# The seventh half batch goes through ordered rows: eighteen units and eight dense pieces in place of sixteen and sixteen

**Profile.** The page is one execution under the profiler, slowest core; times in us unless marked ns, Lnnn a source line. Parts: engine busy times, 40 slices in busy tenths (PEclk is TensorE's granted clock), DMA queues, the critical chain, the costliest instruction groups (busy, mean ns, idle before and its releaser), DMA issues.

```text
span 701.3 us, 12864 instructions
## 1 busy us (share of the span) xinstructions
PE 653.2 (93%) x4759; PEld 292.0 (42%) x4759; DVE 313.2 (45%) x999; ACT 547.8 (78%) x640; POOL 274.9 (39%) x259
## 2 busy tenths in 40 slices
PE   4787999999999999999999999999999998899982
PEld 2322333333333333333333333333334987675651
DVE  2552423444344343734433453345343352465783
ACT  2666899999999999899999999999998433252342
POOL 0809552450560145047005634512552105637611
PEclk9999999999999999999999999999999999899997
DMA  5336997445267335525633586322445689632121
GB/s 160 117 123 196 385 395 256 158 158 166 92 212 237 112 131 194 167 91 196 196 106 122 200 277 186 104 83 101 157 148 185 191 262 293 204 92 70 39 64 38
DMA packets 73253, 116.83 MB, mean 167 GB/s; under 512 B 6561, under 2 KB 48993, under 8 KB 73185
## 3 DMA queue, kind: packets, MB, share of 16 engines
q1 hardware_dynamic: 54656, 102.06, 43.6%
q10 hardware_dynamic: 15456, 7.59, 3.7%
q0 software_dynamic: 3072, 6.30, 2.9%
HBM read 68.73 MB, written 48.76 MB: 168 GB/s over the span
## 4 chain that ended last, share of the span: by engine, by line
PE 72%; DMA 7%; DVE 5%; SPq 4%; ACT 4%; POOL 4%; issue 3%; ACTq 0%; POOLq 0%; DVEq 0%
PE ps L946 27%; PE ps L930 18%; PE ps L1071 6%; PE ps L872 4%; ACT probs L794 4%; DMA queries<-stack_dram 3%; PE ps L1066 3%; DMA stack_dram<-stage 2%; PE ps L963 1%; PE ps L1080 1%; SPq L468 1%; SPq L458 1%; PE ps L995 1%; PE ps L1082 1%; PE ps L992 1%
## 5 line engine op out<-in xcount | busy, mean ns | idle before, releaser
L794 ACT ACTIVATE probs<-ps 128x1024 f32<-128x1024 f32 x512 | 479.8, 1044 | 33.6 <-DVE ps L1397 24.2
L946 PE MATMUL ps<-probs,V 128*18 128x512 f32 x2048 | 272.2, 604 | 0.6 <-ACT probs L794 0.4
L930 PE MATMUL ps<-queries,keys 32*128 32x512 f32 (+3 forms) x1408 | 181.5, 410 | 11.9 <-DMA queries<-stack_dram 7.1
L1397 DVE TENSOR_TENSOR ps<-ps,cpk 128x256 f32<-128x256 f32 x256 | 101.9, 429 | 136.9 <-PE ps L930 122.6
L930 PEld LDWEIGHTS ps<-queries,keys 32*128 32x128 f32 x1408 | 92.3, 183 | 155.7 <-ACT probs L794 86.5
L586 POOL TENSOR_TENSOR stage<-qk,rows_sb 128x512 fp32r<-128x512 f32 x32 | 40.9, 1278 | 133.6 <-DVE qk L1244 128.4
L838 ACT ACTIVATE probs<-ps 128x512 f32<-128x512 f32 x48 | 28.5, 596 | 63.7 <-PE ps L1071 33.9
L628 POOL DMA_INDIRECT sorted_dram<-xn,slots x48 | 47.1, 982 | 62.0 <-ACT probs L794 46.8
L1071 PE MATMUL ps<-xnT,stage 128*128 128x512 f32 x128 | 59.4, 597 | 0.0
L946 PEld LDWEIGHTS ps<-probs,V 128*18 128x18 f32 x2048 | 34.6, 96 | 56.3 <-issue 41.1
L1517 DVE TENSOR_TENSOR probs<-probs,ps 128x512 f32<-128x512 f32 x48 | 32.8, 686 | 53.9 <-PE ps L1071 17.1
(11 more groups left out here) (191 smaller groups left out, 590.8 us busy)
## 6 DMA issues: line engine op xcount, KB each, us to landing
stack_dram<-stage SPq DMA_DIRECT2D x60, 512.0 KB, 6.8
keys<-stack_dram SPq DMA_DIRECT2D x30, 512.0 KB
queries<-stack_dram SPq DMA_DIRECT2D x30, 512.0 KB
keys<-stack_dram SPq DMA_DIRECT2D x30, 256.0 KB
keys<-expert_dram SPq DMA_DIRECT2D x28, 192.0 KB
sorted_dram<-y_pre SPq DMA_DIRECT2D x1, 4096.0 KB, 18.5
rows_sb<-expert_dram SPq DMA_DIRECT2D x16, 192.0 KB
V<-expert_dram SPq DMA_DIRECT2D x16, 192.0 KB
```

The lines of the kernel that those rows point to most:

```text
L794: nc.scalar.activation(probs[:, m % 3, 2 * j:2 * j + 2, :], ps[:, 2 * s:2 * s + 2, :], ACT.Exp, scale=SCALE).then_inc(exp_done, 1)
L930: last = mm(bank[2 * s + i][:, lo:hi], keys[rows, u, kt // CT, v, tok(kt % CT)], queries[rows, u, v, lo:hi], start=True, stop=True)
L946: last = mm(bank[OUT_BANK][32 * i:32 * i + 2 * (HD + 1), :], V[:, c // 2 % 2, kt, k + i, half * (HD + 1):(half + 2) * (HD + 1)], probs[:, ...
L1397: tt(d, d, diag_fix.unsqueeze(1).to_broadcast([P, 2, P]), ALU.mult).then_inc(diag_done, 1)
```

**Old kernel.**

| what | value |
|---|---|
| time, median of 3 | 704.92 us (703.6 to 708.5) |
| profiled execution: time, span | 703.1 us, 701.3 us |
| TensorE busy (share of the span) | 653.2 us (93%) |
| ScalarE busy | 547.8 us (78%) |
| VectorE busy | 313.2 us (45%) |
| GpSimd busy | 274.9 us (39%) |
| last exponential of attention ends | 536.13 us |
| last matmul ends | about 689.3 us |
| HBM traffic over the span | 117.5 MB, 168 GB/s |

**Computes.**

```python
# x: (4, 1024, 128); 16 heads of 8; 8 experts of width 128, top 2; a shared expert of width 256
x = layernorm(x + attention(x))            # latent kv, scores times a decay, softmax, @ Wo
logits = x @ w_router
top_logits, top_idx = top_k(logits, 2)
scores = softmax(top_logits)
for e in range(8):                          # rows sorted by expert
    h1 = permuted * (eid == e) @ fc1_w[e]
    proj, gate = split(h1, 2)
    out_perm += silu(proj) * gate @ fc2_w[e]
moe = (unpermuted(out_perm) * scores).sum(over the 2 experts of a token)
shared = silu(x @ gate_w) * (x @ up_w) @ down_w
x = layernorm(x + moe + shared)
```

**Patch.** The second group becomes half batches 3 to 6, in blocks 32 to 71: two more units, and the eight dense pieces of half batch 6 go, so the list has 34 pieces where it had 40. Its rows are ordered in the last half batch's attention, once the seventh is counted, and all of its 32 sends begin there and go on beside the first pieces (the last 24 of them wait for places in the ring); the last half batch's first layernorm is put between them, its routing power behind them. ScalarE loads the rows of units 8 to 11 together, in the first shared piece behind unit 7. The two weighted sums and the layernorm's statistics of a half batch become three steps that can stand at different pieces. Half batches 5, 6 and 7 are finished behind the last piece.

```diff
--- before.py
+++ after.py
@@ -25,7 +25,7 @@
 NPART = 2
 
 
-GROUPS = [(0, 3, 0, 32), (3, 6, 32, 64)]
+GROUPS = [(0, 3, 0, 32), (3, 7, 32, 72)]
 GROUP = GROUPS[-1][1]
 BLOCKS = GROUPS[-1][3]
 
@@ -194,7 +194,7 @@
         s_pack, s_rows, s_wkv, s_wq, s_wo, s_experts = (sem(n) for n in (
             "pack_loaded", "rows_loaded", "wkv_loaded", "wq_loaded", "wo_wr_loaded", "experts_loaded"))
         experts_joined, rows_cleared = sem("experts_joined"), sem("rows_cleared")
-        rows_sent = [sem("rows_sent0"), sem("rows_sent1")]
+        rows_sent = [sem(f"rows_sent{n}") for n in range(len(GROUPS))]
         x_loaded = [sem("x_loaded0"), sem("x_loaded1")]
         res_loaded = [sem("res_loaded0"), sem("res_loaded1")]
         wkv_added, fold_done, fold_copied = sem("wkv_added"), sem("fold_done"), sem("fold_copied")
@@ -282,20 +282,16 @@
         def piece(kind, *numbers):
             return [(kind,) + (n if isinstance(n, tuple) else (n,)) for n in numbers]
 
-        dense = [[(c, e) for e in range(E)] for c in range(GROUP, NCH)]
-        work = piece("shared", 0) + piece("unit", 0, 1, 2, 3)
-        for u, filler in ((4, piece("dense", dense[0][0])), (6, piece("dense", dense[0][1])), (8, piece("dense", dense[0][2])),
-                          (10, piece("shared", 1)), (12, piece("shared", 2)), (14, piece("dense", dense[0][3]))):
-            work += filler + piece("unit", u, u + 1)
-        work += piece("dense", *dense[0][4:]) + piece("shared", GROUP) + piece("shared", *range(3, GROUP))
-        work += piece("dense", *dense[1]) + piece("shared", LAST)
+        work = piece("shared", 0) + piece("unit", *range(8)) + piece("shared", 1, 2) + piece("unit", 8, 9) + piece("shared", 3)
+        work += piece("unit", 10, 11, 12) + piece("shared", 4) + piece("unit", *range(13, UNITS))
+        work += piece("shared", 5, 6) + piece("dense", *((LAST, e) for e in range(E))) + piece("shared", LAST)
         assert len(work) == UNITS + NCH + E * (NCH - GROUP) and [w[1] for w in work if w[0] == "unit"] == list(range(UNITS))
         FIRST_UNITS = GROUPS[0][3] // UB
 
         LAST_STEPS = {0: "o", 1: "a", 2: "wo", 6: "x", 8: "lg"}
-        FINISH_AFTER = {17: 0, 20: 1, 24: 2, 29: 6, 31: 3, 34: 4, 37: 5, len(work): 7}
-        FINISH_ORDER = list(FINISH_AFTER.values())
-        ROWS_AT = [24, 25, 33, 34, 37, 38] + [len(work)] * 2
+        FINISH_AT = {0: (14, 15, 16), 1: (17, 18, 19), 2: (20, 21, 22), 3: (28, 29, 30), 4: (33, 33, 33), LAST: (34, 34, 34), 5: (34, 34, 34), 6: (34, 34, 34)}
+        FINISH_ORDER = list(FINISH_AT)
+        ROWS_AT = [22, 23, 31, 32, 34, 34, 34, 34]
 
         ring = {}
 
@@ -324,8 +320,8 @@
 
         def fetch_after(c, i):
 
-            n = ring["dn", "unit", (FIRST_UNITS if c < GROUPS[0][1] else UNITS) - 1][0] + (2 * CT * (c % GROUPS[0][1]) + i) * 3 // 2
-            k = [k for k, cc in FINISH_AFTER.items() if c == cc][0]
+            n = [ring["dn", "unit", b1 // UB - 1][0] + (2 * CT * (c - c0) + i) * 3 // 2 for c0, c1, b0, b1 in GROUPS if c0 <= c < c1][0]
+            k = FINISH_AT[c][0]
             return min(n, (ring[("g",) + work[k] + (0,)] if k < len(work) else ring[("dn",) + work[k - 1]])[0])
 
         def ring_bank(name):
@@ -526,7 +522,7 @@
             load_weights(2)
             sp.wait_ge(pv_done, TILES)
             load_weights(3)
-            sp.wait_ge(slots_ready, 4)
+            sp.wait_ge(slots_ready, 2 * len(GROUPS))
             for u in range(UNITS):
                 if u + AHEAD < UNITS:
                     load_weights(u + AHEAD)
@@ -627,7 +623,7 @@
                         pool.wait_ge(begun, n + 2 * s)
                     pool.indirect_dma_start(out=sorted_dram, out_offset=bass.IndirectOffsetOnAxis(ap=slots[:, s, k:k + 1], axis=0),
                                             in_=xn[:, k // CT, tok(k % CT)], in_offset=None,
-                                            bounds_check=BLOCKS * P - 1, oob_is_err=False).then_inc(rows_sent[int(k >= GROUPS[0][1] * CT)], 16)
+                                            bounds_check=BLOCKS * P - 1, oob_is_err=False).then_inc(rows_sent[[k < c1 * CT for c0, c1, b0, b1 in GROUPS].index(True)], 16)
 
             def fetch(c):
 
@@ -670,10 +666,6 @@
 
             for c in range(NCH):
                 d, p = c - 1, c + 2
-                if c == NCH - 1:
-                    pool.wait_ge(slots_ready, 3)
-                    for k in range(12, 15):
-                        send(k, exp_done, 2 * (TPC * c + 4 + 2 * (k - 12)))
                 if c == NCH - 2:
                     for k in range(2, 10):
                         send(k, exp_done, 2 * (TPC * c + 2 * k - 3))
@@ -695,38 +687,40 @@
                 if c == NCH - 2:
                     for k in range(10, 12):
                         send(k, exp_done, 2 * (TPC * c + 2 * k - 1))
-                if c == NCH - 1:
-                    for k in range(15, 19):
-                        send(k, exp_done, 2 * (TPC * c + 12 + 2 * (k - 15)))
                 if p < NCH:
                     split(1, p, 0)
                     split(1, p, 1)
                     split_end()
                 if d >= 0:
                     gap_power(d)
-                if c == NCH - 1:
-                    for k in range(19, 24):
-                        send(k, exp_done, 2 * (TPC * c + 21 + 2 * (k - 19)))
                 if c == NCH - 3:
                     pool.wait_ge(rows_cleared, 16)
                     pool.wait_ge(slots_ready, 1)
                     for k in range(2):
                         send(k, exp_done, 2 * (TPC * c + 28 + 2 * k))
-            ln1_rows(LAST)
+            pool.wait_ge(slots_ready, 3)
+            first = GROUPS[0][1] * CT
+            for k in range(first, GROUP * CT):
+                i = 2 * (k - first)
+                if i < 8:
+                    send(k, exp_done, 2 * (TPC * LAST + 24 + i) if i >= 4 else 0)
+                else:
+                    send(k, ring_ready, (i - 8) // 2)
+                if k == first + 9:
+                    ln1_rows(LAST)
             gap_power(LAST)
 
             def units_stored(n):
                 for buf in range(YD):
                     pool.wait_ge(results_stored[buf], 16 * len(range(buf, n, YD)))
 
-            units_stored(FIRST_UNITS)
             for c in range(GROUP):
-                if c == GROUPS[1][0]:
-                    units_stored(UNITS)
+                for c0, c1, b0, b1 in GROUPS:
+                    if c == c0:
+                        units_stored(b1 // UB)
                 fetch(c)
-                if c in (2, 4, 5):
-                    ln2_powers({2: 0, 4: 2, 5: 4}[c], 2)
-            ln2_powers(NCH - 2, 1)
+                if c in (2, 4, 6):
+                    ln2_powers(c - 2, 3 if c == 6 else 2)
             pool.wait_ge(side_kept, numbers["flag", 0])
             fits = pool.value_load(flag[0:1, 0:1], min_val=0, max_val=P)
             ln2_powers(NCH - 1, 1)
@@ -806,8 +800,9 @@
 
             def load_rows(u):
 
-                if u == FIRST_UNITS:
-                    act.wait_ge(rows_sent[1], 2 * (GROUP - GROUPS[0][1]) * CT * 16)
+                for n, (c0, c1, b0, b1) in enumerate(GROUPS):
+                    if n and u * UB == b0:
+                        act.wait_ge(rows_sent[n], 2 * (c1 - c0) * CT * 16)
                 act.dma_start(unit_rows(u).rearrange("p (k d) -> p k d", k=UB),
                               sorted_dram[u * HALF:(u + 1) * HALF, :].rearrange("(k p) d -> p k d", p=P)).then_inc(unit_rows_loaded[u % AHEAD], 16)
 
@@ -829,7 +824,7 @@
                 if name[0] == "T":
                     nc.scalar.activation(xT_blk[:, name[2] % 2, :], ring_bank(name), ACT.Copy).then_inc(ring_by_act, 1)
                     u = name[2] + AHEAD
-                    if u < UNITS:
+                    if u < UNITS and not FIRST_UNITS <= u < FIRST_UNITS + AHEAD:
                         load_rows(u)
                 elif name[0] == "p":
                     i = pair_no[name[1:]]
@@ -841,6 +836,9 @@
                     if u >= YD:
                         act.wait_ge(results_stored[u % YD], 16 * (u // YD))
                     nc.scalar.activation(y_blk[u % YD], ring_bank(name), ACT.Copy).then_inc(ring_by_act, 1)
+                if name == ("p", "shared", 1, 1):
+                    for u in range(FIRST_UNITS, FIRST_UNITS + AHEAD):
+                        load_rows(u)
                 if unstored is not None:
                     store_results(unstored)
                 unstored = name[2] if name[:2] == ("dn", "unit") else None
@@ -1556,17 +1554,20 @@
 
             finished = [0]
 
-            def combine(c):
-
-                dve.wait_ge(ring_by_dve, ring["dn", "shared", c][2])
-                dve.wait_ge(results_gathered[c % GD], 2 * CT * 16 * (c // GD + 1))
-                for s, w in ((0, w1[c]), (1, w2[c])):
-                    for t in range(CT):
```

(38 more changed lines are left out.)

**Outcome.** Change in run time: +4.2%.

The changed kernel takes 735.52 us (median of 10 runs, 732.55 to 744.6), the kernel before 705.95 us in the same session; the ratio is 1.0416, interval 1.0388 to 1.0445. The profiled execution of the changed kernel has a span of 735.9 us, that of before 701.3 us, so this pair lies 34.6 us apart where the medians lie 29.6 us apart.

A forecast was written before the change was run, and what follows sets the result against it. TensorE, and midway the DMA engines, were taken to bound the stretch after attention. Terms -14.6 + 5 - 8 + 13 + 2 gave -3 us, with VectorE's -5 us -8 us: 697 us, range 687 to 709 us.

The forecast's parts named there:

- Matmul work falls by 14.6 us: Stretch after attention, TensorE: eight dense pieces go (-20.9 us) and two units come (+6.3 us), 14.6 us less matmul work.
- The sends cost their slots on GpSimd and what waits behind them, +5 us: From attention's end: 32 sends at 1.3 us last to about 570 us; routing power and unit 8's rows wait, +5 us.
- The stall near 595 us goes, -8 us: Later units: the 3.7 us stall, slow clock and waits, some 10 us together, mostly go as shared pieces part units, -8 us.
- The tail grows by 13 us, and 2 for gathers that queue ahead: After the last product: half batch 6's gathers (10.4 us), landing and weighted sums add 13 us; earlier gathers queueing, +2 us.
- VectorE no longer holds TensorE, -5 us: The dense half batch's weighted sums on VectorE, which also held TensorE before, go: -5 us.
- The way to the other side, 713 us: Sends hold VectorE and ScalarE 8 us near 570 us, no stalls won back, gathers end 13 us behind last product: 713 us.

**Why the prediction was wrong: the sends cost far more than their slots, and the pieces saved little.**

The prediction was 697 us, a range of 687 to 709, with 0.13 for slower; the kernel takes 735.52 us against 705.95 before. The main cause is the indirect DMAs that the seventh half batch brings behind attention: GpSimd's 32 sends at its end, of which the 24 beside the first pieces cost 17 us (ratio to the kernel before 1.0416 with them, 1.0176 with them left out), and GpSimd's gathers behind the last unit, of which the last 16 with their sums cost 13 us (1.023 without them). Without both the ratio was 1.0044, 26 us less. With two layernorms placed early as well, and the 8 sends inside attention spaced, it was 0.9951, 33 us less than the changed kernel and slightly faster than the kernel before, though with work left out.

Two steps failed. The sends were priced at 5 us and cost 16.7 us in the pieces and about 4 in attention. And 27.6 us were to be saved in the pieces apart from the sends (14.6 for fewer products, 8 for a stall that goes, 5 on VectorE); 6.5 us were saved with the 24 sends left out, 4.5 with all four changes. In the profiled executions attention, for which the sum had no term, took 4.7 us more; the pieces, put at 22.6 us less, took 10.2 more; the tail, put at 15 us more, took 18.5.

Point by point:

- **Matmul work falls by 14.6 us.** The count is right, 8 dense pieces less and 2 units more, but it was taken as time saved. With sends, late gathers and late norms all out of the way, the stretch from the last exponential to the last product was 148.7 us against 153.2 before: 4.5 us saved. Part of the reason is that the units now stand in a row, and their weights come slower than TensorE eats them: in the kernel without late sends and gathers SyncE took about 5 us to issue one unit's four weight loads and four register loads, against 3.1 us on TensorE. Before the change the rounds took as long, but dense pieces stood between the units, and TensorE was busy 10 of 10 us in each window from 550 to 580 us. With all four changes it was busy 22.6 of the 30 us from 560 to 590, against 29.3 before, and waited 1.97 and 3.27 us for weights and 2.09 us for rows. The prediction had put a unit's 1.3 MB at 4.4 us; at the 256 to 275 GB/s of its windows that is 4.7 to 5.1 us, and either is more than 3.1, but it was left out of the sum. No run took the weight loads away, so their share is not measured.
- **The sends cost their slots on GpSimd and what waits behind them, +5 us.** This step failed. The slot of 1.3 us was right (1.28 measured), but with waits and a layernorm between them the sends took 56.8 us and not some 42, to 584.5 us and not 570. And what was to wait behind them hardly did: GpSimd had been idle for 12.7 us when the last half batch's routing power was wanted at 597.2 us, and it stood idle 7.5 us for the layernorm in between. Unit 8's rows came late, 5.94 us after they were asked for at 599.0 us, though the last send had begun at 583.5; they are asked for where ScalarE's program has them. What was left out cost far more: sends back to back held the other engines, 3.8 us inside attention, 9.5 us on ScalarE and 6.4 on VectorE near 554 us, and 13.8 us on VectorE up to 585 us. With the same 32 sends 2.28 us apart none of these waits remained, and the last exponential returned from 53.4 to 49.3 us behind a mark that all traces have (48.7 before the change). The DMA engines were 0.25 busy in the window from 550 to 560 us, so it was not their bandwidth. In all, the 24 late sends cost the pieces 16.7 us (163.4 against 146.7 without them), and the 8 early ones attention 4 us. How the 16.7 us divide is not shown: with the sends spaced the engines were not held, but the kernel took as long (ratio 1.0416), as TensorE then waited 11.0 us for the layernorm and 16.6 us for rows behind the longer queue. No run had the one without the other.
- **The stall near 595 us goes, -8 us.** It did not. That stall stood beside gathers back to back, which stayed, and the same picture came again. In the changed kernel TensorE was busy 5.20 of the 8 us from 628 us, a unit's products with pauses of 1.03 us between them, and ScalarE lay idle 7.49 us:

```profile
633.32 0.38 PE L1064 MATMUL ps<-probs,V 128*128 128x128 f32 x2 [1.03 <-issue]
...
636.34 0.60 ACT L825 ACTIVATE probs<-ps 128x512 f32<-128x512 f32 x1 [7.49 <-PE ps L1064]
```

  In the kernel without late sends and last gathers ScalarE was held 8.0 us up to 619 us, beside gathers, and with all four changes TensorE was busy 1.50 of the 6 us from 610 us. Slow clock came with the waits beside the sends, too: at 580 us the granted clock was 0.52 after an idle stretch, where it was 1.00 before.
- **The tail grows by 13 us, and 2 for gathers that queue ahead.** It grew by 18.5 us. The size was nearly right, but the order of the parts was wrong: not the last product released these gathers, but the last unit's stored results, 41 us later than before (671.9 against 631.0 us), and the 32 gathers then took 47.2 us with the pauses between them, to 719.2 us, past the last product at 705.4. Half batches 5, 6 and 7 all finished there, too, which the sum left out: with the gathers of 5 and 6 cut the tail was 19.6 us, and 14.2 with their norms early, against 12.0 before.
- **VectorE no longer holds TensorE, -5 us.** No run measured this term alone. It can't have come on top of the 14.6 us: the pieces gained 4.5 us in all even with the four changes.
- **The way to the other side, 713 us.** Its parts were the right ones (VectorE and ScalarE held, gathers past the last product), each too small: one hold of 8 us where there were several, nothing for the waits in attention, and nothing for the three finishes.

Why GpSimd's bursts hold VectorE and ScalarE stays open. The queues that moved packets between 550 and 562 us in the changed kernel:

```profile
DMA packets 1142, 0.97 MB, mean 81 GB/s; under 512 B 145, under 2 KB 1014, under 8 KB 1142
...
q0 software_dynamic: 257, 0.52, 13.0%
q10 hardware_dynamic: 885, 0.44, 12.7%
```

There are sends (q0) and rows of units (q10), and no packet of an instruction queue, so late code is not what this wait shows. The Trainium skill, "Runtime: NRT & Kernel Launch", section "Instruction fetch mechanics", says that engines' code is refilled in 16 KiB blocks by DMA; the trace has such packets elsewhere, one on each of two queues around the wait inside attention (530 to 545 us), none in this stretch. The Trainium skill, "SBUF — State Buffer", section "SBUF: two separate sides", has VectorE and GpSimd as the only engines that block each other at SBUF; here ScalarE was held as well, and TensorE was busy 4.17 of 7 us between 553 and 560 us, so a lock of that pair alone does not explain it. The DMA engines were 0.14 busy in those 7 us, but 0.96 beside the gathers from 628 to 636 us, so there their bandwidth is not ruled out.

**What to carry to other kernels.**

Before moving work from dense products to gathered rows, follow the chain of the indirect DMAs to the end of the kernel: when the indices are known, how long the sends last, what stands behind them on GpSimd, when the last block's results are stored, and how many gathers follow at 1.3 us each. If that chain ends behind the last product, fewer products gain nothing. Look in the trace for stretches where all engines idle beside a row of indirect DMAs, and try them a little apart before anything is built on them; but spacing alone gained nothing here, as the rows and the layernorm behind them were needed at once. Work taken off TensorE is time saved only if what feeds it keeps up: compare a unit's transfers and its issue time with its products first. Count late finishes, too: with two of three layernorms behind the last product placed earlier the tail fell from 19.6 to 14.2 us.

**What the runs showed of the hardware that was not expected.**

- A burst of sends from GpSimd, one each 1.28 us, held VectorE and ScalarE for 3.8 to 13.8 us (in the longest, ScalarE ran one operation, at 577.9 us) and TensorE in part. VectorE went on 1.5 to 2.7 us after the burst's last send had begun (at 537.7 us for one that began at 535.7, 560.1 for 557.4, 585.0 for 583.5). The same sends 2.28 us apart held nobody, and neither did those of the kernel before in attention, mostly 1.83 us apart.
- Gathers 1.31 us apart can do the same, though the trace may then name TensorE as what the others waited for. In the changed kernel ScalarE lay idle 7.49 us beside the eight from 624.7 us, and, less clearly, 5.40 us up to 686.2 us beside ten from 671.9 us. It does not always happen: beside the sixteen from 698.2 us VectorE worked 9.02 of the 14 us from 705 us, and in the kernel before TensorE was busy all 13 us from 641 to 654 us beside gathers. What tells these from the others was not tested.
- The granted clock fell to 0.52 in the window at 580 us, after TensorE had been busy 7.20 of the 10 us before. In the window at 600 us, which holds most of the 5.94 us wait for rows, it was 0.71, and the products of shared pieces then took 5.95 us for eight (at 606 us) in place of 3.44.
